# Two decoder layers on one core: new issue orders for the five engines of a four-lane stage

**Profiler page.** The page is one execution under the profiler, slowest core; times in us unless marked ns, Lnnn a source line. Parts: engine busy times, 40 slices in busy tenths (PEclk is TensorE's granted clock), DMA queues, the critical chain, the costliest instruction groups (busy, mean ns, idle before and its releaser), DMA issues.

```text
span 1668.0 us, 32434 instructions
## 1 busy us (share of the span) xinstructions
PE 1237.4 (74%) x12902; PEld 882.6 (53%) x12902; DVE 1085.6 (65%) x2066; ACT 700.0 (42%) x1604; POOL 446.6 (27%) x511
## 2 busy tenths in 40 slices
...
GB/s 245 26 190 110 182 101 114 229 305 333 229 26 14 37 78 79 35 45 30 69 74 49 51 30 24 37 23 15 14 7 7 131 241 146 80 53 61 60 60 36
...
## 3 DMA queue, kind: packets, MB, share of 16 engines
...
...
## 4 chain that ended last, share of the span: by engine, by line
PE 44%; DVE 30%; issue 6%; ACT 6%; DMA 5%; POOL 5%; SPq 2%; POOLq 0%; DVEq 0%
PE ps L1062 31%; PE ps L1236 6%; DVE ptf L1887 5%; PE ps L1065 4%; DVE st L1925 4%; DMA out<-ptf 3%; ACT big L1534 3%; SPq L930 2%; POOL ptf L1633 1%; POOL ptf L1634 1%; DVE st L1870 1%; ACT ptf L1540 1%; DVE big L1873 1%; DVE vhl L1900 1%; POOL qst L1639 1%
## 5 line engine op out<-in xcount | busy, mean ns | idle before, releaser
L1534 ACT ACTIVATE big<-ps,st 128x128 f32<-128x128 f32 x768 | 208.5, 400 | 98.6 <-DVE st L1927 98.6
L1236 PE MATMUL ps<-ident,big 128*128 128x128 f32 x1024 | 185.2, 343 | 45.7 <-DVE ptf L1887 31.7
L1540 ACT ACTIVATE ptf<-ps 128x1024 f16<-128x1024 f32 x128 | 131.0, 1032 | 168.1 <-PE ps L1236 167.8
L1236 PEld LDWEIGHTS ps<-ident,big 128*128 128x128 f32 x1024 | 154.5, 179 | 65.8 <-DVE ptf L1887 31.0
L1887 DVE TENSOR_TENSOR ptf<-ps,ptf 128x1024 f16<-128x1024 f32 x128 | 154.2, 1214 | 49.7 <-ACT ptf L1540 49.6
L1668 POOL TENSOR_TENSOR rstd<-mv,eps 128x1 f32<-128x1 f32 x64 | 12.5, 195 | 544.3 <-DVE mv L1858 544.3
L1925 DVE TENSOR_REDUCE st<-ps 128x8 f32<-128x1024 f32 x96 | 116.4, 1212 | 29.2 <-PE ps L1062 28.6
L1062 PE MATMUL ps<-experts,ptf 128*128 x312 | 100.6, 384 | 0.0
L1633 POOL TENSOR_TENSOR ptf<-big 128x512 f32<-128x512 f32 x40 | 63.2, 1581 | 127.5 <-DVE big L1734 127.5
L869 POOL DMA_INDIRECT out<-ptf x39 | 60.7, 1557 | 136.1 <-DMA out<-ptf 69.8
L1443 ACT ACTIVATE qst<-ptf 128x1024 f16<-128x1024 f32 x32 | 33.8, 1057 | 136.5 <-POOL ptf L1634 136.5
...
## 6 DMA issues: line engine op xcount, KB each, us to landing
...
```

The source lines that it names most:

```text
L1236: m = pe.transpose(ps_f(u, j // 4, P, (j % 4) * P), big[u][:, c], ident[:])
L1534: m = f(big[u][:, i * P:(i + 1) * P], ps_all[u][:, j * P:(j + 1) * P], ACT.Exp, scale=scale, bias=st32[u][:, 3, i:i + 1])
L1540: S(u, f(pt_h[u][:, 1024 * h:1024 * h + 1024], ps_all[u], ACT.Copy), f"pt{n}h{h}")
```

**Old kernel.**

| | us |
|---|---|
| median of 3 runs | 1668.99 |
| lowest and highest run | 1663.14, 1670.45 |
| profiled execution, its own time | 1669.84 |
| its span in the profile | 1668.0 |
| TensorE matmul busy | 1237.4 (74%) |
| VectorE busy | 1085.6 (65%) |
| ScalarE busy | 700.0 (42%) |
| GpSimd busy | 446.6 (27%) |

**Task.**

```python
x = x + _L0_attn_ref(_layernorm(x), ...)            # 32 query heads, 8 key heads, window of 32, rotary, sinks
x = x + _L0_xattn_ref(_layernorm(x), ctx_2048, ...) # 16 heads of 16, cross attention
x = x + _L0_ffn_ref(_layernorm(x), ...)             # router: 8 of 64 expert biases, weighted sum
x = x + _L1_attn_ref(_layernorm(x), ...)            # 32 query heads of 8, local softmax + memory
x = x + _L1_xattn_ref(_layernorm(x), ctx_2048, ctx_2048, ...)
        # scores summed over the batch: masked.sum(axis=0), so all 16 sequences meet here
x = x + _L1_ffn_ref(_layernorm(x), ...)             # 8 experts, 2 per token
```

**Change tried.** The five tables `TENSOR_ORDER`, `SCALAR_ORDER`, `POOL_ORDER`, `VECTOR_ORDER` and `SYNC_ORDER` are written anew. Each holds the same entries as before, in another order; within one lane the sequence of stages is as it was. The stages, buffers, semaphores and all other code are unchanged. The diff of the tables is long; these are the ends of the TensorE and VectorE tables and the head of the SyncE table. Entries of different lanes alternate all along in both versions.

```diff
 TENSOR_ORDER = """
...
-2:S1a 3:T01 0:T4b 1:rwT 2:S1b 3:W0a 1:eb 0:pv4 2:T10 3:W0b 1:tr3 2:T11 0:tr4 1:qkv3 3:P0 0:mx1 2:pv1 0:mx2 1:pk3 2:atr 3:tr1
-1:mem 2:prj 3:q1 1:S3a 2:tr2 1:S3b 2:rl 3:pk1 1:T3a 3:S1a 2:rwT 2:eb 1:T3b 3:S1b 1:pv3 2:tr3 3:T10 1:S4a 2:qkv3 1:S4b 3:T11
-2:pk3 3:pv1 1:T4a 2:mem 3:atr 3:prj 2:S3a 1:T4b 1:pv4 2:S3b 3:tr2 3:rl 1:tr4 2:T3a 1:mx1 3:rwT 1:mx2 3:eb 2:T3b 2:pv3 3:tr3
-2:S4a 3:qkv3 2:S4b 3:pk3 2:T4a 3:mem 3:S3a 2:T4b 2:pv4 3:S3b 2:tr4 3:T3a 2:mx1 2:mx2 3:T3b 3:pv3 3:S4a 3:S4b 3:T4a 3:T4b
-3:pv4 3:tr4 3:mx1 3:mx2
...
+1:pv3 2:pk3 3:rl 1:S4a 2:mem 2:S3a 0:tr4 3:rwT 1:S4b 0:mx1 3:eb 2:S3b 0:mx2 1:T4a 3:tr3 2:T3a 3:qkv3 1:T4b 2:T3b 3:pk3 1:pv4
+2:pv3 3:mem 2:S4a 3:S3a 1:tr4 1:mx1 2:S4b 3:S3b 1:mx2 2:T4a 3:T3a 2:T4b 3:T3b 2:pv4 3:pv3 3:S4a 2:tr4 2:mx1 3:S4b 2:mx2
+3:T4a 3:T4b 3:pv4 3:tr4 3:mx1 3:mx2
 """
...
 VECTOR_ORDER = """
...
-2:a19e 3:t11 2:a20 3:a11 2:mv 1:t4a 2:m3a 3:a13 1:t4b 3:n2 1:a22b 2:m3b 1:n4 3:rl 3:rw 2:t3a 1:acc 3:a17 2:t3b 3:n3 2:a22a
-2:m4a 3:a19 2:m4b 3:a19e 3:a20 3:mv 2:t4a 3:m3a 2:t4b 2:a22b 3:m3b 2:n4 3:t3a 2:acc 3:t3b 3:a22a 3:m4a 3:m4b 3:t4a 3:t4b
-3:a22b 3:n4 3:acc
...
+2:a20 3:rl 1:m4a 2:mv 0:n4 3:rw 2:m3a 1:m4b 3:a17 2:m3b 0:acc 3:n3 1:t4a 2:t3a 3:a19 3:a19e 1:t4b 2:t3b 3:a20 1:a22b 2:a22a
+3:mv 1:n4 2:m4a 3:m3a 2:m4b 3:m3b 1:acc 2:t4a 3:t3a 2:t4b 3:t3b 2:a22b 3:a22a 2:n4 3:m4a 3:m4b 2:acc 3:t4a 3:t4b 3:a22b 3:n4
+3:acc
 """
 SYNC_ORDER = """
-0:q 0:x 0:v 0:c 1:q 1:x 1:v 1:c 2:q 2:x 2:v 2:c 3:q 3:x 3:v 3:c 0:kT 0:q 1:kT 1:q 2:kT 2:q 3:kT 3:q 0:v 0:sx 0:sn 1:v 0:x
...
+0:q 0:x 1:q 0:v 0:c 1:x 2:q 1:v 1:c 2:x 3:q 2:v 2:c 3:x 3:v 3:c 0:kT 0:q 1:kT 1:q 2:kT 2:q 3:kT 3:q 0:v 0:sx 1:v 0:sn 0:x
...
```

More of the change, by code:

```diff
@@ L70 @@
 TENSOR_ORDER = """
[L71 to L93, removed]
@@ L94 @@
-0:eb 3:S4b 0:tr3 1:pk1 3:T4a 0:qkv3 1:S1a 2:T00 3:T4b 0:pk3 2:T01 3:pv4 0:mem 1:S1b 0:S3a 3:tr4 1:T10 3:mx1 2:W0a 3:mx2
-0:S3b 3:S0a 2:W0b 1:T11 0:T3a 2:P0 0:T3b 1:pv1 3:S0b 0:pv3 1:atr 2:tr1 1:prj 2:q1 0:S4a 3:T00 0:S4b 1:tr2 2:pk1 0:T4a 1:rl
-2:S1a 3:T01 0:T4b 1:rwT 2:S1b 3:W0a 1:eb 0:pv4 2:T10 3:W0b 1:tr3 2:T11 0:tr4 1:qkv3 3:P0 0:mx1 2:pv1 0:mx2 1:pk3 2:atr 3:tr1
-1:mem 2:prj 3:q1 1:S3a 2:tr2 1:S3b 2:rl 3:pk1 1:T3a 3:S1a 2:rwT 2:eb 1:T3b 3:S1b 1:pv3 2:tr3 3:T10 1:S4a 2:qkv3 1:S4b 3:T11
-2:pk3 3:pv1 1:T4a 2:mem 3:atr 3:prj 2:S3a 1:T4b 1:pv4 2:S3b 3:tr2 3:rl 1:tr4 2:T3a 1:mx1 3:rwT 1:mx2 3:eb 2:T3b 2:pv3 3:tr3
@@ L99 @@
-2:S4a 3:qkv3 2:S4b 3:pk3 2:T4a 3:mem 3:S3a 2:T4b 2:pv4 3:S3b 2:tr4 3:T3a 2:mx1 2:mx2 3:T3b 3:pv3 3:S4a 3:S4b 3:T4a 3:T4b
-3:pv4 3:tr4 3:mx1 3:mx2
+0:S0a 1:S0a 2:S0a 0:S0b 1:S0b 2:S0b 3:S0a 0:T00 0:T01 1:T00 0:W0a 1:T01 0:W0b 2:T00 0:P0 1:W0a 2:T01 3:S0b 0:tr1 1:W0b 0:q1
+2:W0a 1:P0 0:pk1 2:W0b 0:S1a 3:T00 1:tr1 2:P0 0:S1b 1:q1 3:T01 2:tr1 0:T10 2:q1 1:pk1 0:T11 1:S1a 3:W0a 0:pv1 1:S1b 0:atr
+2:pk1 0:prj 3:W0b 2:S1a 1:T10 3:P0 0:tr2 1:T11 0:rl 2:S1b 1:pv1 0:rwT 0:eb 1:atr 3:tr1 2:T10 1:prj 0:tr3 3:q1 0:qkv3 2:T11
@@ new lines @@
+1:tr2 3:pk1 1:rl 0:pk3 2:pv1 0:mem 1:rwT 3:S1a 0:S3a 1:eb 2:atr 3:S1b 0:S3b 2:prj 1:tr3 3:T10 2:tr2 0:T3a 1:qkv3 2:rl 0:T3b
+3:T11 1:pk3 0:pv3 2:rwT 1:mem 0:S4a 2:eb 1:S3a 3:pv1 0:S4b 3:atr 1:S3b 2:tr3 3:prj 0:T4a 1:T3a 2:qkv3 0:T4b 1:T3b 2:pk3
+0:pv4 1:pv3 2:mem 3:tr2 1:S4a 2:S3a 3:rl 0:tr4 1:S4b 2:S3b 0:mx1 3:rwT 1:T4a 3:eb 0:mx2 2:T3a 0:S0a 3:tr3 2:T3b 3:qkv3 1:T4b
+2:pv3 3:pk3 1:pv4 3:mem 2:S4a 0:S0b 3:S3a 1:tr4 2:S4b 3:S3b 1:mx1 2:T4a 1:mx2 3:T3a 0:T00 2:T4b 1:S0a 3:T3b 2:pv4 0:T01
+1:S0b 3:pv3 2:tr4 0:W0a 2:mx1 3:S4a 0:W0b 2:mx2 0:P0 3:S4b 1:T00 2:S0a 0:tr1 1:T01 3:T4a 0:q1 1:W0a 2:S0b 3:T4b 0:pk1 1:W0b
@@ new lines @@
+0:S1a 3:pv4 1:P0 3:tr4 0:S1b 3:mx1 2:T00 3:mx2 1:tr1 3:S0a 0:T10 2:T01 1:q1 3:S0b 0:T11 2:W0a 2:W0b 1:pk1 0:pv1 2:P0 1:S1a
+0:atr 3:T00 0:prj 2:tr1 3:T01 1:S1b 2:q1 0:tr2 0:rl 3:W0a 1:T10 0:rwT 3:W0b 0:eb 2:pk1 1:T11 3:P0 0:tr3 1:pv1 0:qkv3 2:S1a
+1:atr 3:tr1 1:prj 0:pk3 2:S1b 3:q1 0:mem 1:tr2 0:S3a 2:T10 1:rl 0:S3b 3:pk1 3:S1a 1:rwT 2:T11 1:eb 0:T3a 3:S1b 1:tr3 2:pv1
+1:qkv3 0:T3b 2:atr 3:T10 1:pk3 2:prj 0:pv3 1:mem 0:S4a 3:T11 1:S3a 2:tr2 2:rl 3:pv1 0:S4b 3:atr 1:S3b 3:prj 2:rwT 0:T4a 2:eb
+1:T3a 3:tr2 0:T4b 2:tr3 1:T3b 2:qkv3 0:pv4 1:pv3 2:pk3 3:rl 1:S4a 2:mem 2:S3a 0:tr4 3:rwT 1:S4b 0:mx1 3:eb 2:S3b 0:mx2 0:S0a
@@ new lines @@
+3:tr3 2:T3a 1:T4a 3:qkv3 2:T3b 1:T4b 0:S0b 3:pk3 2:pv3 1:pv4 3:mem 2:S4a 3:S3a 0:T00 1:tr4 3:S3b 2:S4b 1:mx1 0:T01 3:T3a
+1:mx2 2:T4a 1:S0a 3:T3b 2:T4b 0:W0a 1:S0b 3:pv3 2:pv4 0:W0b 3:S4a 0:P0 2:tr4 3:S4b 2:mx1 1:T00 2:mx2 0:tr1 2:S0a 3:T4a 1:T01
+0:q1 2:S0b 3:T4b 1:W0a 1:W0b 3:pv4 0:pk1 1:P0 3:tr4 0:S1a 3:mx1 2:T00 3:mx2 1:tr1 3:S0a 0:S1b 2:T01 1:q1 3:S0b 2:W0a 0:T10
+2:W0b 1:pk1 0:T11 2:P0 0:pv1 1:S1a 3:T00 0:atr 2:tr1 0:prj 3:T01 1:S1b 2:q1 0:tr2 3:W0a 0:rl 1:T10 3:W0b 2:pk1 1:T11 0:rwT
+2:S1a 3:P0 0:eb 1:pv1 2:S1b 1:atr 3:tr1 1:prj 0:tr3 3:q1 2:T10 0:qkv3 1:tr2 3:pk1 1:rl 2:T11 3:S1a 0:pk3 1:rwT 2:pv1 0:mem
@@ new lines @@
+1:eb 0:S3a 2:atr 3:S1b 2:prj 1:tr3 0:S3b 1:qkv3 2:tr2 3:T10 0:T3a 1:pk3 2:rl 3:T11 0:T3b 1:mem 3:pv1 1:S3a 0:pv3 2:rwT 2:eb
+0:S4a 3:atr 1:S3b 3:prj 2:tr3 0:S4b 1:T3a 3:tr2 0:T4a 2:qkv3 1:T3b 0:T4b 2:pk3 1:pv3 0:pv4 2:mem 1:S4a 3:rl 2:S3a 1:S4b
+0:tr4 2:S3b 0:mx1 3:rwT 1:T4a 3:eb 0:mx2 2:T3a 0:S0a 3:tr3 2:T3b 3:qkv3 1:T4b 2:pv3 3:pk3 1:pv4 3:mem 2:S4a 0:S0b 3:S3a
+1:tr4 2:S4b 3:S3b 1:mx1 2:T4a 1:mx2 3:T3a 0:T00 2:T4b 1:S0a 3:T3b 2:pv4 0:T01 1:S0b 3:pv3 2:tr4 0:W0a 2:mx1 3:S4a 0:W0b
+2:mx2 0:P0 3:S4b 1:T00 2:S0a 0:tr1 1:T01 3:T4a 0:q1 1:W0a 2:S0b 3:T4b 0:pk1 1:W0b 0:S1a 3:pv4 1:P0 3:tr4 0:S1b 3:mx1 2:T00
@@ new lines @@
+3:mx2 1:tr1 3:S0a 0:T10 2:T01 1:q1 3:S0b 0:T11 2:W0a 2:W0b 1:pk1 0:pv1 2:P0 1:S1a 0:atr 3:T00 0:prj 2:tr1 3:T01 1:S1b 2:q1
+0:tr2 0:rl 3:W0a 1:T10 0:rwT 3:W0b 0:eb 2:pk1 1:T11 3:P0 0:tr3 1:pv1 0:qkv3 2:S1a 1:atr 3:tr1 1:prj 0:pk3 2:S1b 3:q1 0:mem
+1:tr2 0:S3a 2:T10 1:rl 0:S3b 3:pk1 3:S1a 1:rwT 2:T11 1:eb 0:T3a 3:S1b 1:tr3 2:pv1 1:qkv3 0:T3b 2:atr 3:T10 1:pk3 2:prj 0:pv3
+1:mem 0:S4a 3:T11 1:S3a 2:tr2 2:rl 3:pv1 0:S4b 3:atr 1:S3b 3:prj 2:rwT 0:T4a 2:eb 1:T3a 3:tr2 0:T4b 2:tr3 1:T3b 2:qkv3 0:pv4
@@ L101 @@
+1:pv3 2:pk3 3:rl 1:S4a 2:mem 2:S3a 0:tr4 3:rwT 1:S4b 0:mx1 3:eb 2:S3b 0:mx2 1:T4a 3:tr3 2:T3a 3:qkv3 1:T4b 2:T3b 3:pk3 1:pv4
+2:pv3 3:mem 2:S4a 3:S3a 1:tr4 1:mx1 2:S4b 3:S3b 1:mx2 2:T4a 3:T3a 2:T4b 3:T3b 2:pv4 3:pv3 3:S4a 2:tr4 2:mx1 3:S4b 2:mx2
+3:T4a 3:T4b 3:pv4 3:tr4 3:mx1 3:mx2
 """
 SCALAR_ORDER = """
-0:e00 1:e00 2:e00 0:e01 1:e01 0:h00 0:h01 1:h00 2:e01 0:o00 1:h01 0:o01 2:h00 3:e00 1:o00 2:h01 0:xT1 1:o01 3:e01 0:rq 2:o00
-2:o01 0:qT1 3:h00 1:xT1 3:h01 0:e10 1:rq 2:xT1 3:o00 0:e11 2:rq 1:qT1 0:h10 3:o01 2:qT1 1:e10 0:h11 1:e11 2:e10 0:aT1 1:h10
@@ L105 @@
[L105 to L122, removed]
@@ L123 @@
-3:o00 2:h10 3:o01 1:xT3 2:h11 0:xT4 1:sge 0:mo 1:qT3 2:aT1 3:xT1 1:e3a 2:xT2 3:rq 1:e3b 2:rle 3:qT1 1:h3a 2:wt 3:e10 1:h3b
-3:e11 2:xT3 3:h10 1:e4a 2:sge 3:h11 1:e4b 2:qT3 1:h4a 3:aT1 1:h4b 2:e3a 3:xT2 2:e3b 1:xT4 3:rle 2:h3a 1:mo 3:wt 2:h3b 3:xT3
-2:e4a 3:sge 2:e4b 3:qT3 2:h4a 2:h4b 3:e3a 3:e3b 2:xT4 3:h3a 2:mo 3:h3b 3:e4a 3:e4b 3:h4a 3:h4b 3:xT4 3:mo
+0:e00 1:e00 2:e00 0:e01 0:h00 1:e01 0:h01 1:h00 2:e01 0:o00 1:h01 0:o01 2:h00 3:e00 1:o00 2:h01 0:xT1 1:o01 3:e01 0:rq 2:o00
+0:qT1 2:o01 3:h00 0:e10 1:xT1 0:e11 1:rq 2:xT1 3:h01 0:h10 1:qT1 2:rq 0:h11 1:e10 3:o00 0:aT1 2:qT1 1:e11 3:o01 2:e10 1:h10
@@ new lines @@
+0:xT2 1:h11 0:rle 0:wt 2:e11 1:aT1 3:xT1 2:h10 0:xT3 3:rq 0:sge 2:h11 1:xT2 3:qT1 1:rle 0:qT3 1:wt 3:e10 0:e3a 2:aT1 3:e11
+0:e3b 1:xT3 3:h10 2:xT2 0:h3a 1:sge 2:rle 0:h3b 3:h11 1:qT3 2:wt 0:e4a 1:e3a 3:aT1 0:e4b 1:e3b 2:xT3 0:h4a 1:h3a 2:sge 0:h4b
+1:h3b 2:qT3 3:xT2 1:e4a 2:e3a 3:rle 0:xT4 1:e4b 3:wt 0:mo 2:e3b 1:h4a 2:h3a 3:xT3 2:h3b 0:e00 3:sge 1:h4b 3:qT3 2:e4a 3:e3a
+1:xT4 0:e01 2:e4b 1:mo 3:e3b 2:h4a 3:h3a 0:h00 2:h4b 3:h3b 1:e00 0:h01 2:xT4 0:o00 2:mo 1:e01 0:o01 3:e4a 1:h00 3:e4b 0:xT1
@@ new lines @@
+1:h01 2:e00 3:h4a 0:rq 1:o00 3:h4b 0:qT1 1:o01 2:e01 0:e10 3:xT4 3:mo 0:e11 2:h00 1:xT1 0:h10 2:h01 3:e00 1:rq 0:h11 2:o00
+3:e01 2:o01 1:qT1 0:aT1 3:h00 1:e10 2:xT1 3:h01 0:xT2 1:e11 0:rle 2:rq 3:o00 1:h10 0:wt 3:o01 2:qT1 1:h11 0:xT3 0:sge 1:aT1
+3:xT1 2:e10 0:qT3 2:e11 1:xT2 3:rq 0:e3a 2:h10 1:rle 3:qT1 0:e3b 1:wt 2:h11 3:e10 0:h3a 1:xT3 3:e11 1:sge 0:h3b 2:aT1 3:h10
+1:qT3 3:h11 2:xT2 0:e4a 1:e3a 2:rle 3:aT1 0:e4b 2:wt 1:e3b 0:h4a 1:h3a 3:xT2 0:h4b 2:xT3 1:h3b 2:sge 2:qT3 3:rle 1:e4a 0:xT4
@@ new lines @@
+3:wt 2:e3a 0:mo 1:e4b 2:e3b 3:xT3 2:h3a 0:e00 1:h4a 3:sge 2:h3b 1:h4b 3:qT3 0:e01 0:h00 3:e3a 2:e4a 1:xT4 3:e3b 1:mo 2:e4b
+3:h3a 0:h01 2:h4a 3:h3b 2:h4b 1:e00 0:o00 1:e01 0:o01 3:e4a 2:xT4 2:mo 3:e4b 1:h00 0:xT1 3:h4a 1:h01 2:e00 0:rq 3:h4b 1:o00
+2:e01 1:o01 0:qT1 3:xT4 3:mo 0:e10 2:h00 1:xT1 2:h01 3:e00 0:e11 1:rq 2:o00 0:h10 3:e01 2:o01 1:qT1 0:h11 3:h00 0:aT1 1:e10
+2:xT1 3:h01 1:e11 0:xT2 2:rq 3:o00 1:h10 0:rle 3:o01 2:qT1 1:h11 0:wt 2:e10 1:aT1 3:xT1 2:e11 0:xT3 3:rq 2:h10 1:xT2 3:qT1
+0:sge 1:rle 2:h11 0:qT3 1:wt 3:e10 2:aT1 0:e3a 1:xT3 3:e11 0:e3b 1:sge 2:xT2 3:h10 0:h3a 1:qT3 3:h11 2:rle 0:h3b 2:wt 1:e3a
@@ new lines @@
```

(24 more changed lines are left out.)

56 lines of the change are left out of this document (29 added, 27 removed).

**Forecast.** No single engine was taken to bound the middle; its chain of waits alternates between TensorE (44%) and VectorE (30%). Drain 21 us, start 7 us and four-lane stretch nothing sum to 28 us less: 1641 us, range 1608 to 1668 us.

**After the run.** Faster: a run takes 2.7% less time than it did.

The new tables make the kernel faster: the median falls from 1668.68 us (four runs) to 1621.96 us (runs of 1621.61 to 1622.98), a ratio of 0.9727 with a 95% interval of 0.9703 to 0.975. That is 46.7 us less, where 28 had been forecast. The profiled execution has a span of 1620.0 us (before 1668.0).

A forecast was written before the change was run, and what follows sets the result against it.

The forecast's parts named there:

- The drain term: End of the middle, after lane 0's last entry: with about half the entries left, 21 us less, all on the path.
- the 42 us: Loss in the old drain: its 60.5 us of VectorE work would take 80 us at the four-lane stretch's 75.5%.
- The assumption of no change in the four-lane stretch: While four lanes are under way: small waits, such as ScalarE's 167.8 us for transposes, are spread out; no change.
- The 7 us at the start: First loads: lane 1's queries and keys issued ahead of the weights save 7 us of TensorE's 43.1 us wait.
- The slower case that was named: 500 to 1200 us: worse interleaving makes VectorE's 529 us of work take 756 instead of 700 us; slower, chance 0.14.

**Why the prediction was right, and where it was too small.**

The prediction was faster by 28 us to 1641 us, in a range of 1608 to 1668 us. The kernel became faster by 46.7 us, to 1621.96 us. The direction and the main mechanism held; the sizes of three terms did not, and their errors partly cancel: two were too small and one too large.

**The main cause is the drain.** The change acts on the middle of the program, where four lanes take 16 sequences, one after another in each lane, up to the last addition to `acc`. The drain is its end, where one lane after another has finished its last sequence. In the kernel before, lane 0 ended 133.5 us ahead of lane 3. With the new tables it is 63.9 us. Two lanes or one were left for 71.0 us before, and for 39.7 us now. While one or two lanes are left, an engine finds nothing else to do while it waits. The chain of waits of the kernel before shows this at its end, as a round of one lane's stages (start in us, length in us, what):

```profile
1303.31 1.98 PE ps L1236 x8
1305.31 1.03 ACT ptf L1540
1306.37 1.24 DVE ptf L1887
1307.65 1.98 PE ps L1236 x8
1309.65 1.03 ACT ptf L1540
1310.71 1.24 DVE ptf L1887
```

TensorE, ScalarE and VectorE take turns here, each for 1 to 2 us, and each idles while the others work. The new kernel ends with the same round (the same six lengths from 1254.66 us on); what changed is how long few lanes are left. VectorE was busy only 60.5 of the last 122 us of the middle; with the new tables it is 81.5. Two kernels show the drain as a cause. With the old tables and only each lane's last sequence laid out anew by stage durations, so that the lanes end 65 us apart, the kernel took 1637.85 us: 30 of the 46.7 us. With the new tables and the last sequences laid out by the same rule, but ending 145 us apart, it took 1667.11 us, no faster than before. That second kernel is only a few us behind the new one until nine tenths of VectorE's work are done (1175.2 us beside 1168.5); it then needs 139.5 us for the rest, where the new one needs 104.2. Its last sequences also delay the third one of lane 3, so the pair shows that the layout of the last sequences makes most of the gain, but is not an exact price of the distance between the ends.

**The drain term was too small.** The step "about half of the entries are left, so half of the 42 us comes back, 21 us" undersized it: the last tenth of VectorE's work takes 104.2 us instead of 135.0, which is 31 us, and the kernel with only the last sequences laid out anew gained 30. Counting the entries that follow lane 0's end (69 to 34) gave the direction, but not the size. In the old order the lanes also drift apart from the second sequence on: when the lanes add their shares to `acc`, they stand 96 us apart in the first round, then 134, 154 and 133.5 (after: 87, 90, 88 and 64). This drift did not have to be paid at the end: with only the last sequences laid out anew, the lanes went from 150 us apart to 65.

**The assumption of no change in the four-lane stretch failed.** The prediction put this stretch at nothing, on no other ground than that its waits are small and spread out. VectorE's share from 500 to 900 us went from 75.6% to 78.7%. That is more than scatter: the three kernels that have the old tables up to there show 75.6, 76.9 and 76.9%, and four that have the new ones 78.7 to 79.2%. The kernel with the old tables and only new last sequences stays 16 us behind the new one, so about 16 us are left for the earlier sequences, if the two layouts of the last ones are worth the same. Nine tenths of VectorE's work are done 18 us earlier (1168.5 instead of 1186.3 us), but this is a rough mark: half of the work was done at 820.6 us in the kernel before and at 812.4 us in the one with only new last sequences, under the same tables. Which entries bring the 16 us was not isolated. ScalarE's waits for transposes, 49 us less over the span, are a sign of it, but not a proof.

**The 7 us at the start were wrong.** The prediction took them from the wait for the kept keys. That wait did fall, from 43.1 to 29.2 us, but a wait for the keys of a later lane grew from 5.0 to 13.3 us, and a wait of 11.1 us for another load is new. The last step of the first sequence started at 560.6 us in both kernels. With the old order of the first 16 loads put back, the new kernel took 1622.68 us, and its last addition to `acc` moved by 1.1 us.

**The slower case that was named is real, but did not happen.** It said that strict tables with a worse fit would drop VectorE's share to 70% and give 1697 us. Three orders that were made by stretching each lane's entries in time were slowed by such a misfit, with no instruction more: 1701 us (only the last sequences stretched, on the old tables; VectorE at 58% in that part), 1721 us (the same on the new tables) and 1840 us (all sequences stretched, on the old tables; VectorE at 62.7% from 500 to 900 us). What could not be read from the diff is on which side of this a new set of tables falls. The measured kernel says that here the entries fit.

The Trainium skill, "Perfetto Trace Analysis", section "Optimization Strategy", says that the most-contended engine of a kernel may change from one regime to another, and that interleaving the regimes may then help. The drain is not such a change by this trace: in the kernel before the engines stand in the same order of busy time from 500 to 900 us (TensorE 329.55, VectorE 302.59 us) and in the last 71 us of the middle (34.36 and 29.41 us). What fell there is the work of all engines, since few lanes were left to fill the waits:

```profile
1251.00:1322.00 71.00, 34.36 (x342) 26.18 (x342) 29.41 (x57) 23.46 (x63) 2.21 (x6) 0.52 0.06 18
```
